# Attention weights of a graph layer as two fp32r parts on two rows of one product, and one product tile moved behind another

## The diff under test

The rows of the scores are doubled: the same four head scores stand on rows 0 to 3 and 4 to 7 of each batch's 32 (`apad` has each head's column twice). Rounded weights `attn_r` and unrounded ones are made on all rows. `minus_low` is -1 on the second four rows and 0 elsewhere, so that one more VectorE instruction writes `attn`: the rounded value on the first four rows, the remainder on the second four. `headrow` is fp32r and has ones on both rows of a head, so the product is one fp32r pass where it was fp32. VectorE has three instructions after the reciprocal instead of one. In the head there is one more affine_select on GpSimd and a reduce and a small multiply on VectorE. The second u tile moves behind S tile 3, and ScalarE's copy of it behind that of `sh` tile 3.

```diff
--- before.py
+++ after.py
@@ -59,7 +59,7 @@
     S_JOB, OUT_JOB, LEFT_JOBS = 2 * CB, 2 * CB + NT, 2 * CB + 2 * NT
     PAIRS = NT // 2
     R_JOBS = CB * PAIRS
-    SM = 7
+    SM = 9
 
     x_v = x.rearrange("(c b) (t p) d -> c t p b d", b=CB, p=P)
     out_v = out.rearrange("(c b) (t p) d -> c t p b d", b=CB, p=P)
@@ -95,8 +95,8 @@
         avh, avl = sb("avh", [P, CB, E], F32R), sb("avl", [P, CB, E], F32R)
         wh, wl = sb("wh", [P, 3, D], F32R), sb("wl", [P, 3, D], F32R)
         apad = sb("apad", [P, QUAD])
-        headrow = sb("headrow", [P, CB, D])
-        attn = sb("attn", [P, E])
+        headrow = sb("headrow", [P, CB, D], F32R)
+        attn, attn_r = sb("attn", [P, E], F32R), sb("attn_r", [P, E], F32R)
         logrow = sb("logrow", [P, E])
         seg = sb("seg", [P, E + 1])
         same = sb("same", [P, E])
@@ -161,6 +161,7 @@
         log_rep = edge_ops[:, 0:ET * P].rearrange("p (t q) -> p t q", t=ET)
         ones = sb("ones", [P, P])
         log_eps = small[:, 92:93]
+        in_low, minus_low = small[:, 64:65], small[:, 65:66]
         upto_f, has_f = small[:, 52:56], small[:, 56:60]
         node_u = small[:, 60:64].bitcast(U32)
 
@@ -374,7 +375,7 @@
             pool.wait_ge(const_step, 1)
             pool.affine_select(out=ident[:, :], in_=ident[:, :], compare_op=ALU.not_equal, fill=1.0,
                                base=0, pattern=[[-1, P]], channel_multiplier=1).then_inc(ident_ready, 1)
-            pool.memset(heads, 1.0).then_inc(const_step, 1)
+            pool.memset(heads, 0.0).then_inc(const_step, 1)
             pool.iota(iota_row, pattern=[[1, N]], base=0, channel_multiplier=0,
                       allow_small_or_imprecise_dtypes=True).then_inc(consts, 1)
             pool.iota(iota_c, pattern=[[P, NT]], base=0, channel_multiplier=1,
@@ -382,8 +383,11 @@
             pool.wait_ge(const_step, 2)
 
             by_head = heads.rearrange("q b (h e) -> q b h e", h=H)
-            pool.affine_select(out=by_head, in_=by_head, compare_op=ALU.is_equal, fill=0.0,
-                               base=0, pattern=[[-QUAD, CB], [-1, H], [0, DH]], channel_multiplier=1).then_inc(consts, 1)
+            pool.affine_select(out=by_head, in_=by_head, compare_op=ALU.not_equal, fill=1.0,
+                               base=0, pattern=[[-QUAD, CB], [-1, H], [0, DH]], channel_multiplier=1).then_inc(const_step, 1)
+            pool.wait_ge(const_step, 3)
+            pool.affine_select(out=by_head, in_=by_head, compare_op=ALU.not_equal, fill=1.0,
+                               base=-H, pattern=[[-QUAD, CB], [-1, H], [0, DH]], channel_multiplier=1).then_inc(consts, 1)
             pool.memset(eps[:, :, :], LN_EPS)
             pool.memset(nhalf[:, :, :], -0.5).then_inc(consts, 1)
 
@@ -682,9 +686,8 @@
                 for t in range(NT):
                     act.wait_ge(left_free, LEFT_JOBS * c + S_JOB + t + 1)
                     act.activation(sh[:, t, :], y1[:, t, :], ACT.Copy).then_inc(s_hi, 1)
-                    if attend and t == 2:
-                        for i in range(ET):
-                            u_copy(c - 1, i)
+                    if attend and t >= 2:
+                        u_copy(c - 1, t - 2)
 
             def tail(cc):
                 for t in range(NT - 1):
@@ -996,8 +999,9 @@
                 s_tile(c, 2)
                 if attend:
                     u_tile(c - 1, 0)
+                s_tile(c, 3)
+                if attend:
                     u_tile(c - 1, 1)
-                s_tile(c, 3)
                 if head:
 
                     pe.wait_ge(u_rows, 3)
@@ -1113,6 +1117,9 @@
                 dve.wait_ge(edges_loaded, 64)
                 dve.wait_ge(consts, 5)
                 dve.tensor_copy(headrow[:, :, :], heads)
+                quads = ident[:, :].rearrange("p (b q) -> p b q", b=CB)
+                link(dve.tensor_reduce(in_low, quads[:, :, H:2 * H], mybir.AxisListType.XY, ALU.add))
+                dve.tensor_scalar(minus_low, in_low, -1.0, None, ALU.mult)
                 dve.tensor_copy(rows_f, rows_i)
                 link(dve.tensor_copy(cols_f, cols_i))
                 dve.scalar_tensor_tensor(out=rows_f[:, 0:E], in0=rows_f[:, 0:E], scalar=float(E), in1=iota_row[:, 0:E], op0=ALU.mult, op1=ALU.add)
@@ -1168,7 +1175,7 @@
                     dve.tensor_scalar(onesrc[:, t, :], iota_row, sorted_c[:, t, 0:1], None, ALU.is_equal)
                 for h in range(H):
                     rows = slice(h * DH, (h + 1) * DH)
-                    ins = dve.tensor_scalar(apad[rows, h:h + 1], ones[rows, 0:1], a_c[rows, :], None, ALU.mult)
+                    ins = dve.tensor_scalar(apad[rows, h:2 * H:H], ones[rows, 0:2], a_c[rows, :], None, ALU.mult)
                 link(ins)
 
             def node_counts(tiles):
@@ -1358,7 +1365,11 @@
             def softmax_weights(cc):
 
                 sm(cc, 7, dve.reciprocal(smg[:, :], sme[:, :]))
-                dve.tensor_tensor(attn[:, :], smf[:, :], smg[:, :], ALU.mult).then_inc(attn_ready, 1)
+                dve.tensor_tensor(attn_r[:, :], smf[:, :], smg[:, :], ALU.mult).then_inc(sm_step, 1)
+                sm(cc, 9, dve.tensor_tensor(sme[:, :], smf[:, :], smg[:, :], ALU.mult))
+
+                dve.scalar_tensor_tensor(out=attn[:, :], in0=attn_r[:, :].bitcast(F32), scalar=minus_low, in1=sme[:, :],
+                                         op0=ALU.mult, op1=ALU.add).then_inc(attn_ready, 1)
 
             def softmax_sum(cc):
                 softmax_total(cc)
```

## What the kernel has to compute

```python
def L1(H, W_lin, W_val, a, W_out, A0, src, dst):          # H is x after the first stage, (16, 512, 128)
    Xq = (H @ W_lin.T).reshape(bt, n, h, dh)              # 4 heads of 32, 256 edges
    Xv = (H @ W_val.T).reshape(bt, n, h, dh)
    e = einsum('behd,hd->beh', leaky_relu(Xq[:, src] + Xq[:, dst], 0.2), a)
    e_t = (e + log(A0[src, dst] + 1e-8)[None, :, None]).transpose(1, 0, 2)
    ex = exp(e_t - segment_max(e_t, src, n)[src])
    attn = ex / segment_sum(ex, src, n)[src]
    Vt = Xv[:, dst].transpose(1, 0, 2, 3)
    Y = segment_sum(attn[..., None] * Vt, src, n)
    return Y.transpose(1, 0, 2, 3).reshape(bt, n, d) @ W_out.T
x = layernorm(x + L0(x, adj, ...))                        # L0: 8 Euler steps with the dense 512x512 adjacency
x = layernorm(x + L1(x, ...))
```

## Baseline

| | before |
|---|---|
| time, median of 3 (lowest to highest) | 406.71 us (406.02 to 408.22) |
| the profiled execution: time, span | 406.08 us, 404.3 us |
| busy TensorE, weight load, VectorE, ScalarE, GpSimd | 386.0 (95%), 332.9, 248.2, 146.5, 115.2 us |
| granted TensorE clock, mean | 0.991 |
| chain that ended last | PE 90%, DVE 5%, ACT 2% |
| TensorE's waits from 130 us on, as the view of waits lists them | 3, together 2.3 us, all in the tail |
| fp32r products back to back, start to start | 128 columns 0.11 us, 384 columns 0.173 us, 512 columns 0.227 us |
| tail: weights `attn` end on VectorE, `attention` starts on TensorE | 383.80 us, 384.39 us |
| tail: first u product, last u product | 387.66 us, 390.40 us |
| head: low part of the second power starts on VectorE (4 in 2.48 us), first product that reads it | 26.41 us, 28.51 us |

### One profiled run, no edit

The page is one execution under the profiler, slowest core; times in us unless marked ns, Lnnn a source line. Parts: engine busy times, 40 slices in busy tenths (PEclk is TensorE's granted clock), DMA queues, the critical chain, the costliest instruction groups (busy, mean ns, idle before and its releaser), DMA issues.

```text
span 404.3 us, 5441 instructions
## 1 busy us (share of the span) xinstructions
PE 386.0 (95%) x1970; PEld 332.9 (82%) x1970; DVE 248.2 (61%) x723; ACT 146.5 (36%) x317; POOL 115.2 (28%) x138
## 2 busy tenths in 40 slices
PE   4999999999999999999999999999999999998990
PEld 3778899899888998988889989888899898875680
DVE  6888846355586343855566538555664375578866
ACT  3321322331206233223062672231627722245453
POOL 2501040030024500131656302226564001273214
PEclk9999999999999999999999999999999999999996
DMA  8200000300002400601443105114431130151015
GB/s 223 43 2 0 0 2 0 107 0 2 0 0 83 126 3 0 208 2 52 79 116 120 52 28 165 69 54 78 127 109 52 47 111 2 52 78 28 2 52 156
DMA packets 26943, 24.54 MB, mean 61 GB/s; under 512 B 2978, under 2 KB 20260, under 8 KB 26916
## 3 DMA queue, kind: packets, MB, share of 16 engines
q1 hardware_dynamic: 23348, 17.90, 14.2%
q0 software_dynamic: 2752, 6.29, 7.5%
q10 hardware_dynamic: 816, 0.00, 0.1%
HBM read 15.28 MB, written 8.91 MB: 60 GB/s over the span
## 4 chain that ended last, share of the span: by engine, by line
PE 90%; DVE 5%; ACT 2%; POOL 1%; DMA 1%; issue 0%; SPq 0%; DVEq 0%
PE yps L720 25%; PE left L788 22%; PE left L810 20%; PE att L720 7%; PE yps L753 5%; PE att L776 2%; PE yps L1035 1%; PE att L817 1%; PE att L840 1%; PE yps L732 1%; DMA r<-in_adj_dram 1%; POOL rstd L492 1%; DVE st L1285 1%; DVE xraw L1322 1%; DVE sl L1248 1%; DVE y L1244 1%
## 5 line engine op out<-in xcount | busy, mean ns | idle before, releaser
L720 PE MATMUL yps<-rh,kth 128*128 128x384 f32 x192 | 65.0, 339 | 0.0
L720 PE MATMUL yps<-rh,ktl 128*128 128x384 f32 x192 | 64.2, 335 | 0.0
L720 PE MATMUL yps<-rl,kth 128*128 128x384 f32 x192 | 64.2, 334 | 0.0
L1227 DVE TENSOR_TENSOR ktl<-left,kth 128x512 fp32r<-128x512 f32 x32 | 22.0, 689 | 39.4 <-ACT kth L541 39.4
L1235 DVE TENSOR_TENSOR y2l<-yps,y2h 128x256 fp32r<-128x256 f32 x32 | 13.6, 424 | 51.8 <-ACT y L565 51.5
L564 ACT ACTIVATE y2h<-yps 128x256 fp32r<-128x256 f32 x32 | 12.3, 386 | 75.3 <-PE yps L720 75.3
L720 PEld LDWEIGHTS yps<-rh,kth 128*128 128x128 f32 x192 | 36.1, 188 | 0.5 <-issue 0.2
L397 POOL CAST xh<-xraw 128x512 fp32r<-128x512 f32 x15 | 9.7, 644 | 94.2 <-DVE attn L1361 53.8
L720 PEld LDWEIGHTS yps<-rl,kth 128*128 128x128 f32 x192 | 36.1, 188 | 0.3
L720 PEld LDWEIGHTS yps<-rh,ktl 128*128 128x128 f32 x192 | 36.0, 188 | 0.0
L549 ACT ACTIVATE y<-y,shift,rstd 128x128 f32<-128x128 f32 x48 | 19.5, 482 | 33.0 <-POOL shift L413 25.9
(11 more groups left out here) (296 smaller groups left out, 908.1 us busy)
## 6 DMA issues: line engine op xcount, KB each, us to landing
xraw<-in_x_dram SPq DMA_DIRECT2D x16, 256.0 KB, 4.2
x_rows<-y SPq DMA_DIRECT2D x12, 256.0 KB, 2.0
r<-x_rows SPq DMA_DIRECT2D x3, 1024.0 KB, 5.5
out_dram<-r SPq DMA_DIRECT2D x12, 256.0 KB, 2.3
u_rows_d<-tv SPq DMA_DIRECT2D x6, 256.0 KB, 2.1
r<-in_adj_dram SPq DMA_DIRECT2D x4, 256.0 KB, 4.0
out_dram<-xraw SPq DMA_DIRECT2D x4, 256.0 KB, 2.6
r<-u_rows_d,small POOLq DMA_INDIRECT x12, 5.2
```

What stands on the lines that cost most here:

```text
L720: mm = pe.matmul(out_ap, l, r, start=(i == 0), stop=(i == len(todo) - 1))
L1227: dve.tensor_tensor(ktl[:, b % 2, j, :], left[(j - 1) % 2][:, :], kth[:, b % 2, j, :].bitcast(F32), ALU.subtract).then_inc(left_free, 1)
```

## On the chip

Faster: a run takes 0.98% less time than it did.

| | before | after |
|---|---|---|
| median (lowest to highest) | 406.37 us (405.96 to 408.22) | 402.49 us (402.32 to 402.73) |
| profiled execution: time, span | 406.08, 404.3 us | 402.46, 400.6 us |
| busy TensorE, VectorE | 386.0, 248.2 us | 380.4, 252.9 us |
| last out product to first pick product in the tail, start to start | 0.46 us | 2.22 us |

The ratio is 0.9902, with a 95% interval of 0.9879 to 0.9925: 3.9 us faster, where 4.9 was predicted. The time lies in the stated range of 400.8 to 403.8. The median before was 406.71 us when the forecast was made and is 406.37 with one more execution.

What follows compares the result with a forecast made beforehand. The prediction took TensorE, 95% busy, to bound the kernel. Product 3.75, moved tile 0.87 and tail 0.3 summed to 4.9 us saved, giving 401.9 us, range 400.8 to 403.8, with chance 0.92 of being faster.

Steps and rivals of the forecast that it cites:

- The product: Attention product in the three bodies: fp32r takes 0.48 us instead of 1.73, saving 1.25 us three times, 3.75.
- Moving the second u tile behind S tile 3: Out tile 0 in the bodies: u products fill the pause ahead of S tile 3's readers, saving 0.29 us three times, 0.87.
- the first step: Whole kernel: TensorE, 95% busy, bounds it, so what is saved is TensorE time between the chunks' jobs.
- VectorE's two more instructions stay hidden behind TensorE's work: Bodies: about 0.9 us added on VectorE stays hidden, margins a few tenths; head's low part has over a microsecond of slack.
- The tail: Tail: weights 0.9 us later, attention starts 0.3 later but takes 1.25 less, VectorE takes part; about 0.3 saved.
- The sum: Whole run: 3.75 + 0.87 + 0.3 = 4.9 us saved, 1.2%.
- Bodies: The three chunk bodies: product and moved tile together, 4.62 us forecast.
- The way to no gain: Tail: pauses drop clock to 1.2 GHz, 24 u and 16 scatter products double, some 5 us, 406.5; within 0.5% 0.06, slower 0.02.

## Looking back

### Why the prediction was right, and which steps missed

The change made the kernel 3.9 us faster (406.37 to 402.49; the interval of the ratio is 0.9879 to 0.9925). The main cause is the attention product: four fp32 products of 256 columns, which went through TensorE as eight records in 1.73 us, are four fp32r products in 0.48 us. TensorE is busy 95% of the time, and from 130 us up to the tail no wait of it is listed, so what it saves in the three chunk bodies where this product stands lands in the end of the run. With the product changed alone, and the u tile left where it was, the trace ends 3.9 us earlier than before and the measured time was 402.67 us. The Trainium skill, "FP8 and Floating Point Precision", section "TensorE Precision Notes", says that true fp32 takes four passes through the array; by that rule four products of 256 columns at 2.4 GHz are 4 x 4 x 107 ns, an estimate of 1.71 us, and the trace agrees with 1.73, eight records 0.216 us apart.

**The product, 3.75 us forecast: mechanism right, 3.56 measured.** It was taken as 1.25 us in each of three bodies. From the start of the product to the second product behind it, 1.96 us became 0.71. Over the longer way to the first u product of the last body, 9.89 us became 8.68, 1.21 less, as the first dozen products behind the fp32r form start 0.23 us apart instead of 0.227. With the product changed alone, the first out tile of the tail was added 3.56 us earlier, counted from the same point in the head. One factor was luck: 0.12 us for an fp32r product of 256 columns was taken between 0.11 at 128 and 0.173 at 384 without a reason, where a straight line gives 0.14, and it measured 0.12.

**Moving the second u tile behind S tile 3, 0.87 us forecast: mechanism right in the bodies, but the step left out the tail.** It counted a pause of 0.29 us in out tile 0, three times. The pause is gone, and the bodies gained 1.06 to 1.08 us by it, 0.36 each: the first product behind a pause also takes 0.34 us to the next start instead of 0.227, which was not counted. Over the whole run the move gained nothing that shows: the medians with and without it are 402.49 and 402.67 us, and in the traces the kernel without it ends 0.4 us earlier.

What the step missed outright is that the second u tile is also copied later, stored later and gathered later. In the tail GpSimd first issues two gathers of those rows, each of which holds it for 1.55 to 1.68 us, and only then takes the square root for the first layer norm. Before, GpSimd was idle for 0.78 us between them. After, the moments (means and variances, ready for the root) were there at 351.79 us and the second gather held GpSimd until 353.94, 2.15 us longer; TensorE then waited 1.8 us for the first normalised tile.

Five runs show it. The move made alone in the kernel before took 406.55 us (ratio 1.0012, interval 0.9995 to 1.0030): in its trace the first out tile is added 1.06 us earlier and the run ends 0.5 later, so the gain in the bodies is given back in the tail. The move left out of the last body ended, in the trace, 1.1 us earlier than the move in all three. The changed kernel with each of the tail's first three roots put ahead of a gather on GpSimd took 401.09 us instead of 402.49. The same order in the kernel before took 406.06 us (ratio 0.9997), no difference, so the 1.4 us is what the change had lost and not a gain of the order by itself. With that order in both, the kernel with the tile moved took 401.09 us and the one with the tile left in place 402.20.

**What is saved is TensorE's time, the first step: right in the bodies, not at the head of the tail.** There the two gathers and the root set the time, and part of the lost slack is the product's own doing. In the last body VectorE's attention work starts behind the last split of the right products, at the same distance as before, so it does not move with the 1.2 us that TensorE saves there. With the product changed alone the u rows were copied only 2.4 us earlier while the tail's moments came 3.6 earlier, and the first root already stood 0.5 us behind the gathers. With that slack used up, the 1.08 us that the moved tile gains in the bodies could not reach the end, and the gathers started 0.5 us later than without the move, counted from the same point in the head.

**VectorE's two more instructions stay hidden behind TensorE's work: right.** The weights take 1.28 us from the first instruction behind the reciprocal to the end of the last, 0.86 more than before. The split behind them ended at 170.90 us, TensorE's products that read it began at about 171.3 without a pause. The last split ended at 176.08, and the S product that needs it started at 176.30 us. In the head the reduce and the small multiply take about 0.3 us of VectorE; the low part behind them started at 26.42 us (26.41 before), and the first product that reads it at 28.26.

**The tail, 0.3 us gain forecast (weights later, product shorter): right for that part.** From the first pick product on, the attention product started 0.22 us later and the way from it to the first scatter product was 0.71 shorter, 0.49 net.

**The sum, 4.9 us forecast, about 3.5 in the traces and 3.9 in the medians.** Bodies 4.64 (forecast 4.62), way to the first pick product -1.74 (not forecast), rest of the tail +0.55 (forecast 0.3); the head of the profiled execution was 0.25 earlier, which is not the change's. The miss is the one omitted term, 1.74, with the 0.25 more in the rest of the tail against it. Within the bodies the moved tile's 0.2 more and the product's 0.2 less cancel, so the agreement of 4.64 with 4.62 is in part luck. All of this is read from one trace of each kernel.

**The way to no gain, by a clock that falls in the tail because TensorE pauses around the attention product.** In the profiled execution of the changed kernel the granted clock stayed at 1.00 from 376 to 396 us, with pauses of 0.17 and 0.54 us. A fall does occur, though: with the product alone and GpSimd's new order, the profiled execution shows the granted clock at 0.53 to 0.62 from 386 to 390 us and scatter products 0.43 us apart, behind pauses of 0.18 and 0.53 us, and the part from there to the end takes 15.0 us instead of 13.5. As four other traces have such pauses and no fall, the pauses are not shown to be its cause. The forecast gave some 5 us for it; doubling 24 products of 0.11 us and 16 of 0.227 would be 6.3, and 5 us on top of 401.9 would be 406.9 and not 406.5. It cost 1.5 us in that trace, as the u products kept their 0.11 us and the clock was back at 1.00 by 390 us.

### What to carry to other kernels

On a kernel bound by TensorE, an fp32 product that can be split into high and low parts over unused rows of the contraction took 0.48 us in fp32r instead of 1.73, and the two more VectorE instructions cost nothing where they ended before TensorE needed what stood behind them. When work is moved later to fill a pause, follow what it produces to its last reader: here the store, the gather and the root that GpSimd's program has behind the gather carried a delay of one tile into a layer norm that has nothing to do with it. And when one engine gets faster, list the slack of every chain that does not move with it; 0.78 us of idle time ahead of one small instruction was all there was.

### What the runs showed of the hardware that was not expected

An indirect gather with addition of 128 rows holds GpSimd for 1.55 to 1.68 us each for the issue alone, and a second one follows 0.30 us behind, long before anything has landed (5.2 us from issue to landing at the median).

The time at which TensorE's products in the head reach 0.23 us from start to start differs between executions and moves the whole run. In the profiled execution of the kernel with the tile moved in two bodies of three, the first products of 512 columns are 0.43 us apart from 11.3 us on and 0.23 us from 14.6 us on, though the granted clock of these stretches reads 1.00; in that of the kernel before, 0.23 us from 11.7 us on:

```profile
12.13 0.63 PE L793 MATMUL left<-p1h,xh 128*128 128x512 f32 x1
12.55 0.63 PE L793 MATMUL left<-p1l,xh 128*128 128x512 f32 x1
...
14.61 0.40 PE L793 MATMUL left<-p1h,xh 128*128 128x512 f32 x1
14.85 0.40 PE L793 MATMUL left<-p1l,xh 128*128 128x512 f32 x1
```

Its first transposes of x stand at 45.23 us instead of 43.97, which is why differences of half a microsecond were read from the traces behind that point, and not from the medians. The Trainium skill, "TensorE: Matmul & The Clock Gate", section "Wait — 56ns, not 53.3ns?", gives 426.7 ns from start to start for 512 columns at the lower clock; the trace agrees with 0.43 us.
